# Four buffers with a semaphore each for gathered embedding rows in place of two, and row numbers computed over the ids in place

## The chip, the cores and the metric

The kernel runs on one core of a Trainium2 chip. The metric is device time in microseconds (us) of one execution. The time before is 1225.3 us, the median of three runs (1224.51 to 1225.45).

## The reference

For each of 1024 examples, 39 ids pick one row of 16 numbers out of each of 39 tables. That gives `x` of shape (1024, 39, 16). Three layers of pairwise products follow; then a small tower of three dense layers reads their sums and 16 dense features. Biases, the other tables and the third call are left out here:

```python
e = jnp.stack([tbl_0[ids[:, 0]], ..., tbl_38[ids[:, 38]]], axis=1)
h = x                                              # x is e
for i, (W, b) in enumerate(zip(Ws, bs)):
    z = jnp.einsum('bfd,bgd->bfgd', x, h)
    cur = relu(jnp.einsum('bfgd,fgl->bld', z, Wr) + b)
    h = cur[:, :64]; direct = cur[:, 64:]          # the last layer: all direct
z = jnp.concatenate(outs, axis=1).sum(-1)
y = relu(relu(concat(z, dense_ctx) @ W_top1 + b_top1) @ W_top2 + b_top2) @ W_top3
```

## The kernel before, in words

**Tiling.** The 1024 x 16 columns (example, dimension) are cut into 32 chunks of 512. The loop `blocks` runs over 8 blocks of 4 chunks (`QS = 4`); the last block is written out apart. In each chunk the three layers are lists of jobs (`JOBS`, L54). A job makes one or two tiles of products on VectorE (DVE), and TensorE (PE) contracts them into a PSUM bank of its layer. There are three kinds of job. A natural one (N) goes straight to PE in float32. The split kinds are cut in two float32r parts, `z_hi` (rounded on ScalarE, ACT, L480) and `z_lo` (the difference), and PE multiplies hi by hi, hi by lo and lo by hi weights (`contract`). For kind S, DVE makes the difference (L619); for kind Q, GpSimd (POOL) makes it (L419). There are nine Q jobs in a chunk, four in layer 1 and five in layer 2. "2Q2" is the Q job that begins at tile 2 and has 2 tiles.

**Order of a chunk.** All engines follow one order: layer 1 of chunk c (`0N2 2Q2 4N2 10S2 12Q2 14Q2 6S2 8N2 16S2 18Q2`), layer 0 of chunk c + 1 (`0N2 2S2 4N2 6N1`), layer 2 of chunk c (`0Q2 2N2 4N2 6Q2 8N2 10S2 12Q2 14Q2 16S2 18Q2`). Layer 0 of chunk 0 runs ahead of the loop with natural jobs alone. After the last job of layer 1, ACT writes `h_straight` (L490, L491), and DVE needs it for the first product of layer 2. Rings of 4, 2 and 4 buffers hold products of kind N, S and Q.

**How x comes in.** POOL turns ids into row numbers of one joined table by adding a base per table (`add_bases`, L382). Ten indirect DMAs of 128 rows (L396) gather a chunk into `emb` (two buffers, one semaphore `emb_in` each). From there the rows are stored to a DRAM array `x_rows` (`store_rows`, L266; six DMAs, semaphore `x_stored`). Then they are loaded again as `x_self`, as `x_shift` (four groups of three DMAs, `load_shift`, L302) for layer 0, and as `x_quad` (`load_quad`, L309) for layers 1 and 2. SP issues stores and loads; for chunks 0 and 1 ACT issues stores too (L469, L530). The DMA queue of SP holds the loads in the order in which they are issued.

**POOL's queue.** Ahead of the loop POOL issues the gathers of chunks 0, 1 and 2 (L407 to L413); for chunk 2 it first waits until chunk 0 is stored. In the loop, at the head of chunk c, `gather_rows(c + 3)` (L388) waits until chunk c + 1 is stored and copies the row numbers to `rows_now` (L391). Then come the nine `z_lo` differences, with the ten gathers of chunk c + 3 between them. What is queued behind the wait is so the first `z_lo` of the chunk:

```python
def gather_rows(c, q):
    wait_apart(pool, x_stored, X_STORE * (c - 1))
    nc.gpsimd.tensor_copy(rows_now[q % 2][:], ...).then_inc(rows_copied, 1)
    wait_apart(pool, rows_copied, c - 2)
...
    if more:
        gather_rows(c + 3, q + 3)
    split_lo(lo1[0], c, q)
```

Of the kernel before, what the change touches and what calls it, by code (L numbers as in the profile page):

```python
# [7 lines left out]
I32 = mybir.dt.int32  # L8
# [4 lines left out]
P = 128  # L13
B, F, D = 1024, 39, 16
# [80 lines left out]
def cin_tower(nc, ids, bases, table, dense_t, w_top1, b_top1, w_top2, b_top2, w_top3,  # L95
# [6 lines left out]
    with ExitStack() as ctx:  # L102
        def sb(name, shape, dt=F32):
            return ctx.enter_context(nc.sbuf_tensor(name, shape, dt))
# [4 lines left out]
        def sem(name):  # L109
            return ctx.enter_context(nc.semaphore(name))  # L110


        ids_all = sb("ids_all", [P, CHUNKS, GATHERS], I32)
        bases_sb = sb("bases_sb", [P, GATHERS], I32)
        rows_all = sb("rows_all", [P, CHUNKS, GATHERS], I32)
        rows_now = [sb(f"rows_now{i}", [P, GATHERS], I32) for i in range(2)]
        emb = [sb(f"emb{i}", [P, GATHERS * D]) for i in range(2)]
        x_self = sb("x_self", [P, CH])
        x_shift = sb("x_shift", [P, T0, CH])
        x_quad = [sb(f"x_quad{i}", [P, TX, CH]) for i in range(2)]  # L120
# [57 lines left out]
        w_split_made = sem("w_split_made")  # L178
        rows_made = sem("rows_made")
        rows_copied = sem("rows_copied")  # L180
        emb_in = [sem(f"emb_in{i}") for i in range(2)]
        x_stored = sem("x_stored")
        x_self_in = sem("x_self_in")
        x_shift_in = [sem(f"x_shift_in{g}") for g in range(len(SHIFT_ENDS))]
# [92 lines left out]

        @block.sync
        def _(sp):
            sp.dma_start(ids_all[:], ids).then_inc(ids_in, 16)  # L280
            sp.dma_start(bases_sb[:], bases).then_inc(ids_in, 16)
            sp.dma_start(w0_a, w0a).then_inc(w0_in, 16)
            sp.dma_start(w0_b, w0b).then_inc(w0_in, 16)
            for w, at, w_sem in ((w1, W_AT[1], w_in[0]), (w2, W_AT[2], w_in[1])):
                sp.dma_start(w_all[:, at:at + T1, :], w).then_inc(w_sem, 16)
            for i, b in enumerate((b0, b1, b2)):
                sp.dma_start(bias[i][:], b.rearrange("(p o) -> p o", o=1)).then_inc(small_in, 16)

            def emb_there(i, q):

                wait_apart(sp, emb_in[q % 2], 16 * GATHERS * (QS // 2 * i + q // 2 + 1))

            def store_x(c, q):
                store_rows(sp, c, q % 2, 0, F, range(FL))
                store_rows(sp, c, q % 2, F, XROWS, range(WRAPS))

            def load_self(c):
                for j in range(SPT):
                    rows = slice(j * F, (j + 1) * F)
                    sp.dma_start(x_self[rows], x_rows(0, [[1, F], [1, 1]], c)).then_inc(x_self_in, 16)  # L300

            def load_shift(c, g):  # L302
                t, end = spans(SHIFT_ENDS)[g]
                for j in range(SPT):
                    rows = slice(j * F, (j + 1) * F)
                    sp.dma_start(x_shift[rows, t:end].rearrange("p t n -> p (t n)"),
                                 x_rows(j * T0 + t, [[1, F], [1, end - t]], c)).then_inc(x_shift_in[g], 16)

            def load_quad(c, q, g):  # L309
                t, end = spans(QUAD_ENDS)[g]  # L310
                for k in range(QUADS):
                    sp.dma_start(x_quad[q % 2][k * R:(k + 1) * R, t:end].rearrange("p t n -> p (t n)"),
                                 x_rows(k * TX + t, [[0, R], [1, end - t]], c)).then_inc(x_quad_in[q % 2][g], 16)

            def load_top():

                for k in range(2):
                    sp.dma_start(wt1[:, k, :], w_top1[k * P:(k + 1) * P, :]).then_inc(top_in, 16)
                for g in range(QUADS):
                    sp.dma_start(wt1_dense[g], w_top1[2 * P:, :]).then_inc(top_in, 16)  # L320
                    sp.dma_start(dense[g], dense_t).then_inc(top_in, 16)
                sp.dma_start(wt2, w_top2.rearrange("(k p) n -> p k n", p=P)).then_inc(top_in, 16)
                sp.dma_start(wt3, w_top3).then_inc(top_in, 16)
                sp.dma_start(bt1, b_top1).then_inc(top_in, 16)
                sp.dma_start(bt2, b_top2).then_inc(top_in, 16)

            shift_parts, quad_parts = range(len(SHIFT_ENDS)), range(len(QUAD_ENDS))
            emb_there(0, 0)
            store_rows(sp, 0, 0, 0, F, (0, 1))
            store_rows(sp, 0, 0, F, XROWS, (0,))  # L330
            sp.wait_ge(x_stored, X_STORE)
            load_self(0)
            for g in shift_parts:
                load_shift(0, g)
            for g in quad_parts:
                load_quad(0, 0, g)
            for j in first_jobs:
                wait_made(sp, j, None)
            sp.wait_ge(x_stored, X_STORE * 2)
            load_self(1)  # L340
            for g in shift_parts:
                load_shift(1, g)
            sp.wait_ge(w0_made, 1)
            for g in quad_parts:
                load_quad(1, 1, g)

            def body(i, last):
                for q in range(QS):
                    c = i * QS + q
                    if last and q == QS - 1:  # L350
                        load_top()
                        break
                    two_on = not (last and q == QS - 2)
                    if two_on:
                        emb_there(i, q + 2)
                        store_x(c + 2, q)
                    for j in jobs0:
                        wait_made(sp, j, c)
                    if two_on:
                        wait_apart(sp, x_stored, X_STORE * (c + 3))  # L360
                        load_self(c + 2)
                        for g in shift_parts:
                            load_shift(c + 2, g)
                    for j in jobs2:
                        wait_made(sp, j, c)
                    if two_on:
                        for g in quad_parts:
                            load_quad(c + 2, q, g)

            blocks(sp, body)  # L370

            sp.wait_ge(ps_m_read, 2 * TOP)
            sp.dma_start(out.rearrange("b o -> o b"), y_sb).then_inc(out_stored, 16)
            sp.wait_ge(out_stored, 16)
# [3 lines left out]
        def _(pool):  # L378
# [2 lines left out]

            def add_bases(first, end):  # L382
                nc.gpsimd.tensor_tensor(
                    rows_all[:, first:end], ids_all[:, first:end],
                    bases_sb[:].rearrange("p (o m) -> p o m", o=1).broadcast_to([P, end - first, GATHERS]),
                    ALU.add).then_inc(rows_made, 1)

            def gather_rows(c, q):  # L388

                wait_apart(pool, x_stored, X_STORE * (c - 1))  # L390
                nc.gpsimd.tensor_copy(rows_now[q % 2][:], rows_all[:, bass.ds(c, 1), :].rearrange(  # L391
                    "p o m -> p (o m)")).then_inc(rows_copied, 1)
                wait_apart(pool, rows_copied, c - 2)
# [6 lines left out]

            def gather(q, first, end):
                for m in range(first, end):
                    gather_piece(rows_now[q % 2][:, m:m + 1], q % 2, m)

            add_bases(0, 3)
            pool.wait_ge(rows_made, 1)
            for c in range(3):  # L407
                if c == 2:
                    wait_apart(pool, x_stored, X_STORE)
                for m in range(GATHERS):  # L410
                    gather_piece(rows_all[:, c, m:m + 1], c % 2, m)
                if c == 0:
                    add_bases(3, CHUNKS)  # L413
            pool.wait_ge(rows_made, 2)
# [10 lines left out]
            def body(i, last):  # L425
                for q in range(QS):
                    c = i * QS + q
                    more = not (last and q + 3 >= QS)
                    if more:
                        gather_rows(c + 3, q + 3)  # L430
                    split_lo(lo1[0], c, q)
                    if more:
                        gather(q + 3, 0, 1)
                    split_lo(lo1[1], c, q)
                    split_lo(lo1[2], c, q)
                    if more:
                        gather(q + 3, 1, 4)
                    split_lo(lo1[3], c, q)
                    if more:
                        gather(q + 3, 4, 8)  # L440
                    split_lo(lo2[0], c, q)
                    split_lo(lo2[1], c, q)
                    if more:
                        gather(q + 3, 8, 9)
                    split_lo(lo2[2], c, q)
                    split_lo(lo2[3], c, q)
                    split_lo(lo2[4], c, q)
                    if more:
                        gather(q + 3, 9, GATHERS)
# [423 lines left out]
```

## Time and profile before

| | |
|---|---|
| median of three runs | 1225.3 us |
| the profiled execution's own time | 1225.15 us |
| its span in the profile | 1223.3 us |
| PE busy / DVE / ACT / POOL, share of the span | 97% / 92% / 68% / 82% |
| mean granted TensorE clock | 0.994 of full speed |
| instructions on PE / DVE / ACT / POOL | 4054 / 1043 / 1021 / 643 |

The span runs from the first to the last instruction that the profiler recorded; the execution's own time holds 1.85 us more around it. Engines overlap, so the shares do not add up. Starts of instructions are counted in us from the start of the span. The granted clock is 1.00 at 2.4 GHz and 0.50 at 1.2 GHz. A row's "[5.80 <-DMA ...]" is the idle time of that engine before the row and what ended it.

### The profile page before, as it was taken

How to read it: one execution, taken by the hardware profiler on the slowest of the kernel's cores; microseconds unless marked ns; L12 is line 12 of the kernel's file. 1: busy time of each engine (PE TensorE's matmuls, PEld its weight loads, DVE VectorE, ACT ScalarE, POOL GpSimd, SP SyncE). 2: the span in 40 equal slices, each digit the busy share in tenths (PEclk: the TensorE clock that was granted, in tenths of full speed). 3: DMA queues.
4: the chain of work that ended last, by engine and by line, in shares of the span. 5: the costliest groups of instructions: out<-in, count | busy, mean ns of one | idle time of the engine just before them, and what ended most of it. 6: DMA issues, size and time to landing. Idle time of an engine off the chain costs nothing.

```text
span 1223.3 us, 17533 instructions
## 1 busy us (share of the span) xinstructions
PE 1182.7 (97%) x4054; PEld 762.6 (62%) x4054; DVE 1127.3 (92%) x1043; ACT 836.8 (68%) x1021; POOL 997.5 (82%) x643
## 2 busy tenths in 40 slices
PE   0699999999999999999999999999999999999999
PEld 0366666666666666666666666666666666666653
DVE  3699999999999999999999999999999999999960
ACT  2477766777776677777667777766777776677752
POOL 6688888888888888888888888888888888866640
PEclk9799999999999999999999999999999999999999
DMA  6886565576556556655655665565566556556200
GB/s 188 183 190 140 119 148 122 129 155 149 115 123 140 124 127 152 152 118 120 142 124 125 155 151 120 120 140 124 123 153 153 120 122 138 128 119 148 48 1 1
DMA packets 119953, 157.44 MB, mean 129 GB/s; under 512 B 82251, under 2 KB 88011, under 8 KB 111446
## 3 DMA queue, kind: packets, MB, share of 16 engines
q1 hardware_dynamic: 106694, 154.06, 54.3%
q0 software_dynamic: 10240, 2.64, 2.8%
q10 hardware_dynamic: 2960, 0.18, 0.2%
q14 instruction: 50, 0.41, 0.1%
q8 instruction: 9, 0.15, 0.1%
HBM read 152.93 MB, written 3.87 MB: 128 GB/s over the span
## 4 chain that ended last, share of the span: by engine, by line
PE 96%; DMA 1%; POOL 1%; issue 1%; ACT 0%; DVE 0%; ACTq 0%; SPq 0%; POOLq 0%
PE ps_layer L700 93%; PE self_ps L734 1%; POOL emb L396 1%; DMA x_rows<-emb 1%; PE h_straight L734 1%; PE h_turned L734 1%; PE ps_layer L734 1%; POOL z_lo L419 0%; ACTq L272 0%; DMA x_self<-x_rows 0%; DMA emb<-table,rows_all 0%; DMA bases_sb<-bases 0%; ACT h_turned L498 0%; ACT h_straight L491 0%; DVE z_pool L612 0%
## 5 line engine op out<-in xcount | busy, mean ns | idle before, releaser
L419 POOL TENSOR_TENSOR z_lo<-z_pool,z_hi 128x1024 fp32r<-128x1024 f32 x288 | 684.8, 2394 | 107.0 <-ACT z_hi L480 95.1
L700 PE MATMUL ps_layer<-z_nat,w_all 128*128 128x512 f32 (+1 forms) x1092 | 510.4, 597 | 32.0 <-DVE z_nat L612 32.0
L700 PE MATMUL ps_layer<-z_hi,w_hi 128*128 128x512 f32 (+1 forms) x958 | 469.6, 490 | 0.0
L700 PE MATMUL ps_layer<-z_hi,w_lo 128*128 128x512 f32 (+1 forms) x958 | 379.1, 396 | 0.0
L480 ACT ACTIVATE z_hi<-z_pool 128x1024 fp32r<-128x1024 f32 x288 | 303.4, 1053 | 81.7 <-DVE z_pool L612 70.1
L700 PEld LDWEIGHTS ps_layer<-z_nat,w_all 128*128 128x128 f32 (+1 forms) x1092 | 207.9, 191 | 210.1 <-issue 183.8
L396 POOL DMA_INDIRECT emb<-table,rows_now x290 | 276.7, 954 | 66.5 <-issue 59.4
L480 ACT ACTIVATE z_hi<-z_ps 128x1024 fp32r<-128x1024 f32 (+1 forms) x191 | 196.0, 1026 | 195.9 <-DVE z_ps L612 184.9
L700 PE MATMUL ps_layer<-z_lo,w_hi 128*128 128x512 f32 (+1 forms) x958 | 302.2, 396 | 6.4 <-POOL z_lo L419 6.4
L619 DVE TENSOR_TENSOR z_lo<-z_ps,z_hi 128x1024 fp32r<-128x1024 f32 (+1 forms) x191 | 233.7, 1224 | 5.0 <-ACT z_hi L480 5.0
L700 PEld LDWEIGHTS ps_layer<-z_hi,w_hi 128*128 128x128 f32 (+1 forms) x958 | 180.9, 189 | 88.3 <-issue 53.4
L700 PEld LDWEIGHTS ps_layer<-z_hi,w_lo 128*128 128x128 f32 (+1 forms) x958 | 180.9, 189 | 87.2 <-issue 53.2
L612 DVE TENSOR_TENSOR z_nat<-x_quad,h_straight 128x1024 f32<-128x1024 f32 x192 | 230.3, 1213 | 4.5 <-DMA x_quad<-x_rows 4.5
L612 DVE TENSOR_TENSOR z_pool<-x_quad,h_turned 128x1024 f32<-128x1024 f32 x192 | 232.9, 1213 | 0.0
L700 PEld LDWEIGHTS ps_layer<-z_lo,w_hi 128*128 128x128 f32 (+1 forms) x958 | 179.5, 189 | 51.5 <-POOL z_lo L419 7.3
L498 ACT ACTIVATE h_turned<-ps_layer,bias 32x512 f32<-32x512 f32 x256 | 164.9, 644 | 4.1
L612 DVE TENSOR_TENSOR z_ps<-x_quad,h_turned 128x1024 f32<-128x1024 f32 x128 | 156.4, 1222 | 0.0
L612 DVE TENSOR_TENSOR z_pool<-x_quad,h_straight 128x1024 f32<-128x1024 f32 x96 | 116.8, 1217 | 28.1 <-ACT h_straight L491 28.1
L612 DVE TENSOR_TENSOR z_nat<-x_shift,self_ps 117x1024 f32<-117x1024 f32 (+1 forms) x97 | 100.5, 1036 | 7.9 <-issue 4.5
L490 ACT ACTIVATE h_straight<-ps_layer,bias 64x512 f32<-64x512 f32 x64 | 41.5, 648 | 54.9 <-PE ps_layer L700 54.1
L642 DVE TENSOR_REDUCE sum<-r 128x512 f32 (+1 forms) x66 | 44.8, 678 | 4.7 <-ACT r L514 4.7
L491 ACT ACTIVATE h_straight<-ps_layer,bias 64x512 f32<-64x512 f32 x64 | 41.7, 652 | 0.8
(49 smaller groups left out, 278.6 us busy)
## 6 DMA issues: line engine op xcount, KB each, us to landing
x_quad<-x_rows SPq DMA_DIRECT2D x256, 256.0 KB, 4.7
x_shift<-x_rows SPq DMA_DIRECT2D x288, 156.0 KB
x_quad<-x_rows SPq DMA_DIRECT2D x128, 128.0 KB
x_self<-x_rows SPq DMA_DIRECT2D x96, 78.0 KB
x_shift<-x_rows SPq DMA_DIRECT2D x96, 78.0 KB
emb<-table,rows_now POOLq DMA_INDIRECT x290
x_rows<-emb SPq DMA_DIRECT2D x153, 20.0 KB
w_all<-w SPq DMA_DIRECT2D x2, 1280.0 KB, 9.2
```

The lines of the kernel that those rows point to most:

```text
L396: nc.gpsimd.indirect_dma_start(out=emb[slot][:, m * D:(m + 1) * D], out_offset=None, in_=table, in_offset=bass.IndirectOffsetOnAxis(ap=row ...
L419: nc.gpsimd.tensor_tensor(part(z_lo, job, c, q), z_of(job, c, q), part(z_hi, job, c, q).bitcast(F32), ALU.subtract).then_inc(lo_made[PSPLI ...
L480: nc.scalar.activation(part(z_hi, job, c, q), z_of(job, c, q), ACT.Copy).then_inc(hi_made[kind], 1)
L490: nc.scalar.activation(h[0][0:H, :], ps[layer][0:H, :], ACT.Relu, bias=bias[layer][0:H, :])
L491: nc.scalar.activation(h[0][H:P, :], ps[layer][0:H, :], ACT.Relu, bias=bias[layer][0:H, :]).then_inc(h_made[layer], 1)
L498: relu = nc.scalar.activation(h[1][k * R:(k + 1) * R, :], ps[layer][g, :], ACT.Relu, bias=bias[layer][g, :])
L612: nc.vector.tensor_tensor(z_of(job, c, q), x, h.rearrange("p (o n) -> p o n", o=1).broadcast_to([job.parts, job.n, CH]), ALU.mult).then_in ...
L619: nc.vector.tensor_tensor(part(z_lo, job, c, q), z_of(job, c, q), part(z_hi, job, c, q).bitcast(F32), ALU.subtract).then_inc(lo_made[DSPLI ...
L642: nc.vector.tensor_reduce(total[:, bass.ds(c * BC, BC)], r[:].rearrange("p (b d) -> p b d", d=D), mybir.AxisListType.X, ALU.add).then_inc( ...
L700: return nc.tensor.matmul(ps[bank][:], w[0:rows, at + t, :], v[0:rows, t, :], start=first and j is jobs[0] and t == 0, stop=last and j is ...
L734: mm = nc.tensor.matmul(top_bank(n)[0:w.shape[-1], :], w, v, start=first and k == 0, stop=last and k == len(terms) - 1)
```

## The change

`ids_all` goes; the ids are loaded into `rows_all`, and `add_bases` adds the bases in place. `emb` and `emb_in` become four (one for each chunk of a block) in place of two. The gathers of chunk 2 ahead of the loop no longer wait. `gather_rows` for chunk c + 3 now waits until chunk c (before: chunk c + 1) is stored, and also until the gathers of chunk c + 1 have landed. The slots in the stores and waits of SP follow the new count.

```diff
--- before.py
+++ after.py
@@ -110,11 +110,10 @@
             return ctx.enter_context(nc.semaphore(name))
 
 
-        ids_all = sb("ids_all", [P, CHUNKS, GATHERS], I32)
         bases_sb = sb("bases_sb", [P, GATHERS], I32)
         rows_all = sb("rows_all", [P, CHUNKS, GATHERS], I32)
         rows_now = [sb(f"rows_now{i}", [P, GATHERS], I32) for i in range(2)]
-        emb = [sb(f"emb{i}", [P, GATHERS * D]) for i in range(2)]
+        emb = [sb(f"emb{i}", [P, GATHERS * D]) for i in range(QS)]
         x_self = sb("x_self", [P, CH])
         x_shift = sb("x_shift", [P, T0, CH])
         x_quad = [sb(f"x_quad{i}", [P, TX, CH]) for i in range(2)]
@@ -178,7 +177,7 @@
         w_split_made = sem("w_split_made")
         rows_made = sem("rows_made")
         rows_copied = sem("rows_copied")
-        emb_in = [sem(f"emb_in{i}") for i in range(2)]
+        emb_in = [sem(f"emb_in{i}") for i in range(QS)]
         x_stored = sem("x_stored")
         x_self_in = sem("x_self_in")
         x_shift_in = [sem(f"x_shift_in{g}") for g in range(len(SHIFT_ENDS))]
@@ -277,7 +276,7 @@
 
         @block.sync
         def _(sp):
-            sp.dma_start(ids_all[:], ids).then_inc(ids_in, 16)
+            sp.dma_start(rows_all[:], ids).then_inc(ids_in, 16)
             sp.dma_start(bases_sb[:], bases).then_inc(ids_in, 16)
             sp.dma_start(w0_a, w0a).then_inc(w0_in, 16)
             sp.dma_start(w0_b, w0b).then_inc(w0_in, 16)
@@ -288,11 +287,11 @@
 
             def emb_there(i, q):
 
-                wait_apart(sp, emb_in[q % 2], 16 * GATHERS * (QS // 2 * i + q // 2 + 1))
+                wait_apart(sp, emb_in[q % QS], 16 * GATHERS * (i + q // QS + 1))
 
             def store_x(c, q):
-                store_rows(sp, c, q % 2, 0, F, range(FL))
-                store_rows(sp, c, q % 2, F, XROWS, range(WRAPS))
+                store_rows(sp, c, q % QS, 0, F, range(FL))
+                store_rows(sp, c, q % QS, F, XROWS, range(WRAPS))
 
             def load_self(c):
                 for j in range(SPT):
@@ -353,7 +352,7 @@
                     two_on = not (last and q == QS - 2)
                     if two_on:
                         emb_there(i, q + 2)
-                        store_x(c + 2, q)
+                        store_x(c + 2, q + 2)
                     for j in jobs0:
                         wait_made(sp, j, c)
                     if two_on:
@@ -381,13 +380,14 @@
 
             def add_bases(first, end):
                 nc.gpsimd.tensor_tensor(
-                    rows_all[:, first:end], ids_all[:, first:end],
+                    rows_all[:, first:end], rows_all[:, first:end],
                     bases_sb[:].rearrange("p (o m) -> p o m", o=1).broadcast_to([P, end - first, GATHERS]),
                     ALU.add).then_inc(rows_made, 1)
 
-            def gather_rows(c, q):
-
-                wait_apart(pool, x_stored, X_STORE * (c - 1))
+            def gather_rows(i, c, q):
+
+                wait_apart(pool, x_stored, X_STORE * (c - 2))
+                wait_apart(pool, emb_in[(q - 2) % QS], 16 * GATHERS * (i + (q - 2) // QS + 1))
                 nc.gpsimd.tensor_copy(rows_now[q % 2][:], rows_all[:, bass.ds(c, 1), :].rearrange(
                     "p o m -> p (o m)")).then_inc(rows_copied, 1)
                 wait_apart(pool, rows_copied, c - 2)
@@ -400,15 +400,13 @@
 
             def gather(q, first, end):
                 for m in range(first, end):
-                    gather_piece(rows_now[q % 2][:, m:m + 1], q % 2, m)
+                    gather_piece(rows_now[q % 2][:, m:m + 1], q % QS, m)
 
             add_bases(0, 3)
             pool.wait_ge(rows_made, 1)
             for c in range(3):
-                if c == 2:
-                    wait_apart(pool, x_stored, X_STORE)
                 for m in range(GATHERS):
-                    gather_piece(rows_all[:, c, m:m + 1], c % 2, m)
+                    gather_piece(rows_all[:, c, m:m + 1], c, m)
                 if c == 0:
                     add_bases(3, CHUNKS)
             pool.wait_ge(rows_made, 2)
@@ -427,7 +425,7 @@
                     c = i * QS + q
                     more = not (last and q + 3 >= QS)
                     if more:
-                        gather_rows(c + 3, q + 3)
+                        gather_rows(i, c + 3, q + 3)
                     split_lo(lo1[0], c, q)
                     if more:
                         gather(q + 3, 0, 1)
```

## Rows read from the trace of the kernel before

**Rows 1.** Page, busy us (share of the span) and instructions of each engine.
```profile
PE 1182.7 (97%) x4054; PEld 762.6 (62%) x4054; DVE 1127.3 (92%) x1043; ACT 836.8 (68%) x1021; POOL 997.5 (82%) x643
```

**Rows 2.** Chain that ended last, in order of time: start us, us, what.
```profile
41.65 6.26 DMA x_rows<-emb
...
48.70 2.37 POOL z_lo L419
...
51.12 1119.25 PE ps_layer L700 x3890
```

**Rows 3.** Waits, whole span: engine, line, waited for, us in total, times, longest.
```profile
POOL rows_now L391 <- DMA x_rows<-emb: 5.8, 1, 5.8
...
PE ps_layer L700 <- POOL z_lo L419: 6.4, 2, 5.7
```

**Rows 4.** Waits from 80 to 1160 us (no row of PE is among them).
```profile
POOL z_lo L419 <- ACT z_hi L480: 79.4, 69, 5.9
```

**Rows 5.** Timeline of POOL, 0 to 80 us: start, us, engine, line, what [idle before].
```profile
41.42 0.94 POOL L396 DMA_INDIRECT emb<-table,rows_all  x1 [0.30 <-issue]
...
52.22 4.67 POOL L419 TENSOR_TENSOR z_lo<-z_pool,z_hi 128x1024 fp32r<-128x1024 f32 x2
...
60.53 2.38 POOL L419 TENSOR_TENSOR z_lo<-z_pool,z_hi 128x1024 fp32r<-128x1024 f32 x1
...
69.59 2.38 POOL L419 TENSOR_TENSOR z_lo<-z_pool,z_hi 128x1024 fp32r<-128x1024 f32 x1 [1.82 <-ACT z_hi L480]
```

**Rows 6.** Timeline of ACT and its DMA issues, 38 to 70 us.
```profile
38.39 0.95 ACTq L272 DMA_DIRECT2D x_rows<-emb  x2
...
42.49 1.06 ACT L480 ACTIVATE z_hi<-z_pool 128x1024 fp32r<-128x1024 f32 x1 [2.32 <-issue]
...
65.75 0.65 ACT L490 ACTIVATE h_straight<-ps_layer,bias 64x512 f32<-64x512 f32 x1 [3.08 <-PE ps_layer L700]
...
68.35 1.06 ACT L480 ACTIVATE z_hi<-z_pool 128x1024 fp32r<-128x1024 f32 x1 [1.29 <-DVE z_pool L612]
```

**Rows 7.** Timeline of DVE, 52 to 68 us.
```profile
52.80 1.21 DVE L612 TENSOR_TENSOR z_pool<-x_quad,h_turned 128x1024 f32<-128x1024 f32 x1
...
58.12 1.23 DVE L619 TENSOR_TENSOR z_lo<-z_ps,z_hi 128x1024 fp32r<-128x1024 f32 x1 [4.11 <-ACT z_hi L480]
...
61.53 1.21 DVE L612 TENSOR_TENSOR z_nat<-x_shift,self_ps 117x1024 f32<-117x1024 f32 x1
...
67.09 1.22 DVE L612 TENSOR_TENSOR z_pool<-x_quad,h_straight 128x1024 f32<-128x1024 f32 x1 [2.57 <-ACT h_straight L491]
```

**Rows 8.** Timeline of PE, 56 to 135 us.
```profile
65.08 0.63 PE L700 MATMUL ps_layer<-z_lo,w_hi 128*128 128x512 f32 x2
65.55 1.88 PE L700 MATMUL ps_layer<-z_nat,w_all 117*128 117x512 f32 x4
...
72.17 0.63 PE L700 MATMUL ps_layer<-z_lo,w_hi 128*128 128x512 f32 x2
...
88.86 0.63 PE L700 MATMUL ps_layer<-z_lo,w_hi 128*128 128x512 f32 x2
...
101.19 1.88 PE L700 MATMUL ps_layer<-z_nat,w_all 117*128 117x512 f32 x4
```

**Rows 9.** Stretches: us, busy PE, PEld, DVE, ACT, POOL, clock, DMA share, GB/s.
```profile
46.00:48.40 2.40, 0.00 (x0) 0.00 (x0) 2.40 (x4) 1.11 (x2) 0.19 (x1) 1.00 0.02 1
...
55.25:56.00 0.75, 0.75 (x4) 0.50 (x3) 0.00 (x0) 0.00 (x0) 0.75 (x1) 0.99 1.08 216
48.50:56.60 8.10, 5.48 (x12) 3.14 (x13) 5.51 (x6) 2.15 (x3) 7.73 (x4) 0.58 0.79 207
```

**Rows 10.** Timeline of SP's DMA issues, 0 to 80 us.
```profile
49.10 4.92 SPq L306 DMA_DIRECT2D x_shift<-x_rows  x12
```

**Rows 11.** Page, DMA queues: packets, MB, share of 16 engines' span.
```profile
q0 software_dynamic: 10240, 2.64, 2.8%
```

**Rows 12.** Waits of SP's queue, 80 to 1160 us: us in total, times, longest.
```profile
SPq L236 <- DMA emb<-table,rows_now: 162.2, 23, 7.5
```

## Prediction

> **What bounds the kernel now.** I read the shares of the engines first, then the chain that ended last, then the waits, then the timelines around the one place that the waits point to. PE is busy for 97% of the span [rows 1]. The chain says more: from 51.12 on, PE runs for 1119.25 us without handing over to anything [rows 2], and no wait of PE is listed between 80 and 1160 us [rows 4]. POOL has room there, since it waits 79.4 us in all for ACT [rows 4]. So no work taken off another engine in the loop can pay. Only what makes PE's unbroken run begin earlier, or speeds up its first microseconds, can.
>
> What the run waits for stands in three rows of the chain: the stores of chunk 1 land at 41.65 + 6.26 = 47.91, POOL makes its first `z_lo` from 48.70 to 51.07, and PE starts at 51.12 [rows 2]. POOL was idle for 5.8 us ahead of this, with only "DMA x_rows<-emb" as the reason, and PE idle for 5.7 us behind it [rows 3]. That is the head wait of `gather_rows(3)`: POOL wants chunk 1 stored, because the gathers of chunk 3 would overwrite its buffer. The `z_lo` queued behind the wait has nothing to do with that buffer.
>
> **The change part by part.**
>
> *The head wait.* After the change POOL wants chunk 0 stored and the gathers of chunk 1 landed. Chunk 0's x is long in use by then. ACT's own stores of chunk 1 wait for the same gathers and start at 38.39 [rows 6], so neither holds POOL at 42.36, when its last gather is issued (41.42 + 0.94) [rows 5]. The copy of the row numbers fits in the next microsecond. The last thing to come is then `z_hi`, at 42.49 + 1.06 = 43.55 [rows 6]. I put `z_lo` at 43.60 to 45.97 (2.37 us as before) and PE at 46.02: 5.10 us earlier. PE had work until 51.12 - 5.7 = 45.4 [rows 2, 3], so it idles 0.6 us instead of 5.7.
>
> *The clock.* In the idle stretch the granted clock stays at 1.00 to 48.40; over 48.50 to 56.60 its mean is 0.58, and from 55.25 on it is 0.99 [rows 9]. So it fell to half at about 48.45, late in the idle time, and 6.8 us at 0.50 and 1.3 us at 1.00 make that mean. PE's first 4.1 us of the run were at half clock. With PE back at 46.02 there is nothing for it to fall in. The price: the jobs from the first `z_lo` to the end of layer 1 took 65.55 - 51.12 = 14.43 us in chunk 0 and 101.19 - 88.86 = 12.33 us in chunk 1 [rows 2, 8], a difference of 2.10 us. PE would end layer 1 at 58.35, which is 7.20 us earlier. POOL allows just that. It shifts by 5.10, so its fourth `z_lo` (60.53 + 2.38) is ready at 57.81 [rows 5], and PE asks for it at 65.08 - 7.20 = 57.88 [rows 8].
>
> *What is late next.* The loads of `x_shift` for chunk 1 do not move. They need chunk 1 stored and are issued from 49.10 on [rows 10]. DVE's third product of layer 0 (at 61.53 before [rows 7]) needs the third group. Ahead of its end lie three `x_self` loads of 78 KiB and nine loads of 156 KiB (39 rows, two tiles of 2 KiB each), 1.68 MB together. At the 207 GB/s of 48.50 to 56.60 [rows 9] that takes 8.1 us, to 56.6. A landing comes later than its bytes: DMA share was down to 0.02 from 46.0 on [rows 9], and yet the stores counted as landed only at 47.91 [rows 2], 1.9 us later. That puts the third group at 58.5 (an estimate). Gathers of chunk 3 that now fall among these loads add a little: 2.8% of the span for 320 gathers [rows 11] is 0.11 us each, for two more of them 0.2 us. So 58.7.
>
> DVE would be there earlier. It was free at 52.80 + 1.21 and then stood 4.11 us for a `z_hi` whose buffer PE gave back late [rows 7]. With PE ahead this wait goes, and the third product could start at 61.53 - 4.11 = 57.42. It starts at 58.7. From there to the first product of layer 2 are 67.09 - 2.57 - 61.53 = 2.99 us of DVE work [rows 7], so that product starts at 61.7, 5.4 us earlier. `h_straight` no longer holds it (65.75 - 7.20 plus two writes of 0.65, about 59.9 [rows 6]). Behind it hang ACT's `z_hi` (68.35 [rows 6]) and POOL's `z_lo` (69.59 + 2.38 = 71.97 [rows 5]), which PE took at 72.17 [rows 8] with 0.2 us to spare. Moved by 5.4, this `z_lo` lets PE go on 5.6 us earlier than before; PE idles 1.6 us for it. From then on every engine runs its old order, 5.6 us earlier.
>
> *Ends.* If `x_shift` did not matter the gain would be 7.2; if it landed 1 us later than I put it, 4.6. I keep 5.6, as the estimate follows the actual bytes of that stretch.
>
> *The rest costs nothing.* The dropped wait of chunk 2's gathers never held: they go out one after the other with 0.30 us between them [rows 5]. The looser store wait in the loop changes nothing, as POOL waits there for ACT alone [rows 4]. The second wait adds two instructions to POOL's queue in 29 chunks. Below nothing they cannot be. At most I take the 0.30 us of a gather's issue [rows 5], 8.7 us in all, and the 79.4 us for ACT cover it [rows 4]; without that cover the gain would be gone. Bases added in place, the two larger buffer lists and the loads and gathers themselves are the same instructions and bytes as before: no term.
>
> **Sum.** The profiled execution took 1225.15 us, 1.85 more than its span. 1225.15 - 5.6 = 1219.55; its median lies 0.15 higher, so 1219.7 us. A change of 0.2% (2.5 us) is about what a measurement can tell from none.
>
> **Rivals.**
>
> (a) *The loads land in time*, and PE keeps all 7.2 us: 1218.1. For it: the landing is estimated to a microsecond only. Against it: 1.3 us are missing. Chance 0.10.
>
> (b) *The clock is still at half at 46*, so only the 5.1 us of the wait come: 1220.2, with `x_shift` no longer holding anything up. Against it stands the 1.00 at 46.00 to 48.40 [rows 9]. Chance 0.15. The Trainium skill (TensorE: Matmul & The Clock Gate, Part 1: The HAM clock gate) says that the monitor is not started with the kernel, so that the moment of the rise differs from run to run; by that rule the changed kernel could meet the half clock here, and the sum would be that of (b). No second run in these rows shows how much it moves.
>
> (c) *`x_shift` lands still later* (59.7 or more), as the earlier gathers cost more than their share: 1220.7 to 1222. Chance 0.04.
>
> (d) *Nothing moves*, since another wait holds POOL to about 48: the new one, if chunk 1's gathers landed late. 1225.3. ACT's start at 38.39 speaks against it [rows 6]. Chance 0.08.
>
> (e) *Slower.* The new wait holds POOL at the head of each chunk, ahead of the chunk's first `z_lo`. SP's queue does wait for gathers, 162.2 us in 23 waits, 7.05 each [rows 12]. If POOL stood so long in 29 chunks, less the 2.6 us per chunk that it has (79.4 in about 30), it would be 29 x 4.4 = 128 us, about 1348 us in all with the gain at the start. It decides only once gathers have not landed about a chunk (1119.25 / 32 = 35 us) after they were issued, because POOL waits for those of chunk c + 1, issued two chunks back. The longest wait of SP is 7.5. Chance 0.04.
>
> **Numbers.** The forecast has 0.59. Faster: 0.59 + 0.10 + 0.15 + 0.04 = 0.88; same 0.08; slower 0.04. The range takes in (a), (b) and most of (c), with half a microsecond of spread between runs: 1217.6 to 1221.5.
>
> **What would show it.** In the profile after: no wait of POOL's copy for `x_rows`; the first `z_lo` at 43.6 and PE's at 46.0; clock 1.00 from 46 through 56; DVE's 4.11 us gone, in its place a wait of some 1.3 us for "DMA x_shift"; then a wait of PE of 1 to 2 us for POOL's first `z_lo` of layer 2. I am wrong if the first `z_lo` still stands near 48, if the clock is at 0.50 after 46, or if new waits of POOL turn up in the loop.

## The result and the profile after

The changed kernel takes 1219.55 us (median of six runs, 1219.19 to 1221.24) where the kernel before takes 1224.99: ratio 0.9959, 95% interval 0.9946 to 0.9972. That is 5.4 us less; 1219.7 was forecast. The profiled execution, which the rows below show, was the slowest of the six: 1221.24 us, with a span of 1219.4. So its rows show a gain of 3.9 us only, and why it is not 5.4 can be read in them.

The chain that ended last in the profile after (start us, us, what), to be read beside [rows 2]:

```profile
41.51 6.53 DMA x_rows<-emb
52.54 7.62 DMA x_shift<-x_rows
60.27 1.01 DVE z_nat L610
...
63.22 1.14 DVE z_pool L610
64.38 1.06 ACT z_hi L478
65.63 2.38 POOL z_lo L417
68.05 1098.40 PE ps_layer L698 x3824
```

The stores of chunk 1 are still on it, from 41.51 to 48.04. But they now go on into the `x_shift` load of chunk 1, and from there over DVE, ACT and POOL to PE's first `z_lo` of layer 2, where PE's unbroken run begins (68.05, where it was 72.17 before [rows 8]).

POOL's timeline after, beside [rows 5]:

```profile
42.61 0.20 POOL L391 COPY rows_now<-rows_all 128x10 int32 x1
43.92 2.38 POOL L417 TENSOR_TENSOR z_lo<-z_pool,z_hi 128x1024 fp32r<-128x1024 f32 x1 [1.11 <-ACT z_hi L478]
...
65.62 2.38 POOL L417 TENSOR_TENSOR z_lo<-z_pool,z_hi 128x1024 fp32r<-128x1024 f32 x1 [2.49 <-ACT z_hi L478]
```

The copy follows the last gather at once. The first `z_lo` waits 1.11 us for `z_hi` and for nothing else; it came at 48.70 before.

DVE's timeline after, beside [rows 7]:

```profile
53.03 1.21 DVE L610 TENSOR_TENSOR z_pool<-x_quad,h_turned 128x1024 f32<-128x1024 f32 x1
54.21 1.22 DVE L617 TENSOR_TENSOR z_lo<-z_ps,z_hi 128x1024 fp32r<-128x1024 f32 x1
...
60.27 1.22 DVE L610 TENSOR_TENSOR z_nat<-x_shift,self_ps 117x1024 f32<-117x1024 f32 x1 [2.37 <-DMA x_shift<-x_rows]
```

The 4.11 us ahead of DVE's `z_lo` are gone. In their place stand 2.37 us ahead of the third product of layer 0.

PE's timeline after, beside [rows 8]:

```profile
46.36 0.72 PE L698 MATMUL ps_layer<-z_lo,w_hi 128*128 128x512 f32 x2 [1.02 <-POOL z_lo L417]
...
58.89 1.88 PE L698 MATMUL ps_layer<-z_nat,w_all 117*128 117x512 f32 x4
...
62.68 0.73 PE L698 MATMUL ps_layer<-z_lo,w_hi 117*128 117x512 f32 x2 [0.98 <-DVE z_lo L617]
...
68.05 0.72 PE L698 MATMUL ps_layer<-z_lo,w_hi 128*128 128x512 f32 x2 [1.14 <-POOL z_lo L417]
```

PE ends layer 1 at 58.89 in place of 65.55, 6.66 us earlier. By 68.05 only 4.12 us of this lead are left: most of the rest goes into two stops, 0.98 us at 62.68 and 1.14 us at 68.05. Both hang on the product at 60.27.

Stretches after, columns as in [rows 9]:

```profile
46.00:48.40 2.40, 2.04 (x7) 1.24 (x7) 2.40 (x3) 1.13 (x2) 2.23 (x3) 1.00 0.07 5
48.50:56.60 8.10, 8.10 (x32) 5.75 (x31) 8.06 (x9) 4.41 (x5) 7.31 (x6) 1.00 0.77 187
```

PE is busy without a break and the clock is at 1.00 (mean 0.58 before). The DMA engines moved 187 GB/s in this stretch, where 207 had been the rate before. The waits from 80 to 1155 us, beside [rows 4]: POOL has the same wait for ACT (79.4 before), and none of PE or for stores is listed.

```profile
POOL z_lo L417 <- ACT z_hi L478: 79.9, 69, 5.9
```

### The profile page after: what moved, and what is told of

Its sections match the earlier page's. It is cut to its first block, busy times and chain, and to the rows that moved or that the text cites. A ratio compares the mean times of both kernels' runs of the same rounds, so it can differ in the third digit from the quotient of the medians.

```text
span 1219.4 us, 17568 instructions
## 1 busy us (share of the span) xinstructions
PE 1181.8 (97%) x4054; PEld 761.7 (62%) x4054; DVE 1127.4 (92%) x1043; ACT 837.2 (69%) x1021; POOL 997.9 (82%) x643
## 4 chain that ended last, share of the span: by engine, by line
PE 94%; DMA 2%; POOL 1%; issue 1%; ACT 1%; SPq 0%; DVE 0%; ACTq 0%; DVEq 0%; POOLq 0%
PE ps_layer L698 92%; PE self_ps L732 1%; POOL emb L396 1%; DMA x_rows<-emb 1%; DMA x_shift<-x_rows 1%; PE h_straight L732 1%; PE h_turned L732 1%; PE ps_layer L732 1%; POOL z_lo L417 0%; SPq L305 0%; DVE z_nat L610 0%; DVE z_pool L610 0%; DMA emb<-table,rows_all 0%; ACT z_hi L478 0%; DMA bases_sb<-bases 0%
```

## The experiments

All comparisons are with the kernel before in the same job (median 1225.07 to 1225.26); the ratio is given with its 95% interval.

**The changed kernel again (e1, e11).**

> The changed kernel once more, to see how far its start moves from run to run. My theory (the head wait gives 5.1 us, the kept clock 2.1 us, and the landing of the third x_shift group of chunk 1 takes some of it back): about 1219.5 us, 5.5 under the kernel before, and whatever this profile's span is, it follows from one row: the span is shorter than 1223.3 by as much as PE's first z_lo matmul of layer 2 stands ahead of 72.17. With the third group landing near 58.5 that is 5.6 us, with 60.3 as in the first profile of the changed kernel about 4. Rival (the spread comes from the loop or the tail): the span and that row do not go together.

> The changed kernel in the same job, for the comparison with the other two: 1219.6. Its span should again be 1151.2 us plus the start of PE's first z_lo matmul of layer 2, as in all ten profiles so far (1151.05 to 1151.35).

Measured: 1219.96 us (ratio 0.9962, 0.9948 to 0.9975) and 1220.16 (0.9957, 0.9943 to 0.9971). One row does account for each span. This table holds all profiles; the last column is the span less the start of PE's first `z_lo` matmul of layer 2:

| kernel | span | PE's first `z_lo` of layer 2 | difference |
|---|---|---|---|
| before | 1223.3 | 72.17 | 1151.1 |
| changed, first profile | 1219.4 | 68.05 | 1151.4 |
| changed again (e1) | 1217.7 | 66.59 | 1151.1 |
| changed again (e11) | 1218.3 | 67.24 | 1151.1 |
| store wait back (e2) | 1222.8 | 71.75 | 1151.1 |
| first z_lo ahead of the wait (e3) | 1219.0 | 67.82 | 1151.2 |
| short x_shift loads (e4) | 1216.1 | 64.90 | 1151.2 |
| stores on SP (e5, e10) | 1216.5, 1218.7 | 65.18, 67.40 | 1151.3, 1151.3 |
| clock kept (e6) | 1220.4 | 69.28 | 1151.1 |
| five waits (e7) | 1217.5 | 66.25 | 1151.3 |
| x_shift late (e8) | 1220.0 | 68.80 | 1151.2 |
| three z_lo first (e9) | 1239.5 | 67.55 | 1172.0 |
| two buffers (e12) | 1217.9 | 66.56 | 1151.3 |

All but e9 take 1151.1 to 1151.4 us from there on. So neither the change nor these experiments did anything to the loop or the tail, and what is to be explained lies ahead of 72 us.

**The store wait put back (e2).**

```diff
-                wait_apart(pool, x_stored, X_STORE * (c - 2))
+                wait_apart(pool, x_stored, X_STORE * (c - 1))
```

> The changed kernel with one edit: gather_rows again waits until chunk c + 1 is stored. Four buffers, four semaphores, the wait for landed gathers and the in-place bases stay. My theory (only the place up to which POOL waits ahead of chunk 0's first z_lo counts): 1225 us, as the kernel before; first z_lo at 48.7, PE at 51.1, clock at half until 55. Rival (the buffers, or apart semaphores, pay by themselves): 1219.5 to 1222.

Measured: 1225.04 us, ratio 1.0001 (0.9992 to 1.0010). POOL's timeline and a stretch of it:

```profile
47.66 0.19 POOL L391 COPY rows_now<-rows_all 128x10 int32 x1 [5.36 <-DMA x_rows<-emb]
```

```profile
48.50:51.00 2.50, 0.39 (x1) 0.39 (x2) 2.50 (x4) 2.34 (x4) 2.35 (x2) 0.50 0.70 207
```

Wait and half clock are back, and with them the whole time. The four buffers, their semaphores, the added wait and the bases added in place cost and bring nothing by themselves, to within 0.1%.

**The first z_lo ahead of the wait, two buffers (e3).** The kernel before with

```diff
-                    if more:
-                        gather_rows(c + 3, q + 3)
                     split_lo(lo1[0], c, q)
                     if more:
+                        gather_rows(c + 3, q + 3)
```

> The kernel before, two buffers, with one edit: POOL makes the first z_lo of each chunk ahead of gather_rows and its wait. My theory: the first z_lo is at 43.6 as in the changed kernel, PE goes on at 46.0 at full clock; the wait now stands ahead of the second z_lo, which comes at 49.7 to 52.1 where PE wants it at 50.6, the third ends at 54.5 where PE wants it at about 53.6, and the fourth at 60.6. Layer 1 ends about 4.4 us earlier than before, and POOL, late by the gathers behind the fourth, costs 0.4 more: gain 4.0, about 1221.0 us. Rival (four buffers are what pays): no gain, 1225. Second rival (x_shift alone decides): as the changed kernel, 1219.5.

Measured: 1221.43 us, ratio 0.9971 (0.9961 to 0.9982), a gain of 3.7. PE's timeline:

```profile
45.76 0.73 PE L699 MATMUL ps_layer<-z_lo,w_hi 128*128 128x512 f32 x2 [1.37 <-POOL z_lo L419]
...
52.14 0.73 PE L699 MATMUL ps_layer<-z_lo,w_hi 128*128 128x512 f32 x2 [1.61 <-POOL z_lo L419]
54.48 0.73 PE L699 MATMUL ps_layer<-z_lo,w_hi 128*128 128x512 f32 x2 [0.68 <-POOL z_lo L419]
```

The first stop is short, the second and third are the ones foretold. Most of the gain comes with two buffers.

**Short x_shift loads (e4)**, in `load_shift(1, g)` for the third and fourth group (the DRAM side, shortened to match, is left out here):

```diff
-                    rows = slice(j * F, (j + 1) * F)
+                    rows = slice(j * F, j * F + 1)
```

> The changed kernel; the loads of the third and fourth x_shift groups of chunk 1 bring one row in place of 39, so chunk 1's layer 0 works on left-over rows in the rest. My theory (the landing of these loads takes back part of the gain): DVE's third product of layer 0 waits no more and starts at 57.4, its first product of layer 2 at 60.4, 6.7 us earlier than before, and PE gains 6.9 us: 1218.1 us, 1.4 under the changed kernel or more where that one's loads land late. Rival (the gap to 7.2 has another cause): 1219.5, as the changed kernel. Second rival (the clock gives nothing): not under 1219.9.

Measured: 1218.57 us, ratio 0.9956 (0.9942 to 0.9969), 1.4 under e1 in the same job. The medians differ as foretold, though the runs of the two overlap (1217.88 to 1221.68 against 1219.55 to 1220.56). DVE's third product and POOL's first `z_lo` of layer 2:

```profile
56.80 1.22 DVE L617 TENSOR_TENSOR z_nat<-x_shift,self_ps 117x1024 f32<-117x1024 f32 x1
```

```profile
62.45 2.39 POOL L424 TENSOR_TENSOR z_lo<-z_pool,z_hi 128x1024 fp32r<-128x1024 f32 x1
```

DVE waits no more. POOL's `z_lo` follows its gathers without a gap and ends at 62.45 + 2.39 = 64.84, and PE takes it at 64.90 (table): POOL now sets PE's start.

**x_shift made late (e8).**

```diff
+                if g == 2:
+                    for j in range(SPT):
+                        sp.dma_start(spare[j * F:(j + 1) * F],
+                                     x_rows(j * T0 + 4, [[1, F], [1, 2]], 1)).then_inc(spare_in, 16)
                 load_shift(1, g)
```

> The changed kernel; ahead of the third x_shift group of chunk 1 SP issues three transfers of the same size that nobody needs (0.48 MB into a spare DRAM tensor). My theory (the landing of that group sets PE's lead): at about 207 GB/s it lands 2.3 us later, DVE's first product of layer 2 starts that much later, and the run takes 2 to 2.5 us longer than the changed kernel: about 1222. Rival (PE's lead is set by POOL or ACT): under 0.5 us more.

Measured: 1221.81 us, ratio 0.9975 (0.9966 to 0.9985), 2.4 us over e7 in the same job, which runs as the changed kernel does. DVE's timeline:

```profile
61.01 1.22 DVE L617 TENSOR_TENSOR z_nat<-x_shift,self_ps 117x1024 f32<-117x1024 f32 x1 [3.14 <-DMA x_shift<-x_rows]
```

e4 and e8 together show that this landing sets how much of the gain is kept.

**The clock kept by other matmuls (e6).** The kernel before, with the first block of PE written out and, in chunk 0 ahead of the first wait for `z_lo`:

```diff
+                        if type(c) is int and c == 0 and j is jobs1[1]:
+                            for _ in range(20):
+                                nc.tensor.matmul(ps[2][:], w_hi[0:rows, s, :], hi[0:rows, 0, :], start=True, stop=True)
                         pe.wait_ge(lo_made[j.kind], ...)
```

> The kernel before; PE's first block of chunks is written out, and in chunk 0, between the hi matmuls of its first Q job and the wait for z_lo, PE does 20 matmuls more into a bank that nobody reads then. This fills PE's 5.7 us of idle time to about 50.1 and moves no wait. My theory (2.1 us of the gain are the clock): PE still starts its first z_lo matmul at 51.1, but at clock 1.00; layer 1 ends 2.1 us earlier and so does the run: 1222.9. Rival (the half clock costs nothing, as something else is late anyway): 1225.

Measured: 1223.24 us, ratio 0.9986 (0.9977 to 0.9995), 1.8 us less. A stretch, and PE's first `z_lo` matmul and its first one behind layer 1:

```profile
48.50:51.00 2.50, 2.39 (x10) 1.50 (x9) 2.50 (x4) 1.37 (x3) 2.34 (x2) 1.00 0.75 219
```

```profile
50.06 0.72 PE L700 MATMUL ps_layer<-z_lo,w_hi 128*128 128x512 f32 x2
...
62.58 1.88 PE L700 MATMUL ps_layer<-z_nat,w_all 117*128 117x512 f32 x4
```

POOL still waits for the stores ahead of its first `z_lo` (5.14 us in this profile, 5.80 before). From there to the end of layer 1 PE takes 12.52 us at full clock, where it took 14.43: 1.91 us for the clock alone. That PE's first block is written out does nothing that shows: from its first `z_lo` of layer 2 on the table has the 1151.1 us of the kernel before.

**Five waits (e7)**: the new wait stands five times.

> The changed kernel; the wait for landed gathers in gather_rows stands there five times, eight more instructions on POOL's queue in each of 29 chunks. My theory (POOL's own waits for ACT cover the added wait): 1219.7, no change. Rival (what the added wait costs is part of the gap between 7.2 and the measured gain): at 0.05 us an instruction 8 x 29 x 0.05 = 11.6 us on POOL, and a part of that on the whole, 1221 to 1231.

Measured: 1219.45 us, ratio 0.9959 (0.9945 to 0.9973): no cost. POOL's timeline shows why:

```profile
113.82 0.95 POOL L397 DMA_INDIRECT emb<-table,rows_now  x1 [0.16 <-issue]
114.79 0.20 POOL L392 COPY rows_now<-rows_all 128x10 int32 x1
```

The copy starts 0.02 us after the end of the gather ahead of the waits. In 28 chunks of the loop this gap is 0.02 us at most with five waits, and 0.01 us with one: waits that are already met take POOL no time that can be seen.

**Chunk 1's stores on SP (e5, e10)**: `emb_there(0, 1)` and `store_x(1, 1)` behind SP's loads of chunk 0, and ACT's stores left out.

> The changed kernel with the six stores of chunk 1 issued by SP, behind its loads of chunk 0, in place of ACT. SP is free then, and ACT's z_hi no longer stands behind the issues. My theory (what is left of the start is the chain from chunk 1's gathers over its stores to the third x_shift group): the six issues take 2 us in place of 4, the stores land about 46, x_shift's third group about 56.6, and DVE's third product (ready at 57.4) waits no more; the first z_lo comes about 0.5 us earlier too, as z_hi does. Gain over the changed kernel 1.5 to 2.2 us: about 1217.5. Rival (the stores land when the DMA engines have worked off the loads of chunk 0, whoever issues them): 1219.5, or worse by up to 1 us where the earlier stores hold up x_quad of chunk 0, for which DVE waits 4 us already.

> The kernel with chunk 1's stores on SP once more, as its profile (third product of layer 0 at 57.4) and its median did not agree. If the stores on SP help, its median is 1 us or more under the changed kernel's in the same job (1218.5 against 1219.6). Rival (the stores land when chunk 0's loads are worked off, 8.5 to 9 us behind DVE's first x_quad product in every profile so far, whoever issues them): no difference over 0.5 us.

Measured: 1220.03 (ratio 0.9960, 0.9946 to 0.9973) and 1220.40 us (0.9957, 0.9944 to 0.9971), where e7, which runs as the changed kernel does, has 1219.45 and e11 1220.16 in the same jobs: my theory fell. POOL's first `z_lo` did come earlier (42.75 and 42.89 in place of 43.92), and that brought nothing either. SP's timeline in e5 and, second, in e10:

```profile
46.64 1.16 SPq L299 DMA_DIRECT2D x_self<-x_rows  x3
```

```profile
48.06 1.16 SPq L299 DMA_DIRECT2D x_self<-x_rows  x3
```

The loads behind the stores start at 46.6 and 48.1 here, and from 46.8 to 48.3 in the other profiles. In e5 and e10 that is 8.5 and 9.1 us after DVE's first `x_quad` product (38.13, 38.99), with ACT's stores 8.5 to 9.1 (7.9 in e2). So who issues the stores does not decide when they land, as far as two profiles can tell; that it is the loads of chunk 0 ahead of them fits this, but was not tried.

**Three z_lo first (e9) and two buffers (e12).** e9 is the kernel before with `gather_rows`, wait and copy included, behind the third `z_lo`. e12 has the copy at the head of the chunk and only the wait there:

```diff
-                wait_apart(pool, x_stored, X_STORE * (c - 1))
+                wait_apart(pool, emb_in[q % 2], 16 * GATHERS * (QS // 2 * i + (q - 2) // 2 + 1))
...
                     split_lo(lo1[1], c, q)
                     split_lo(lo1[2], c, q)
                     if more:
-                        gather(q + 3, 1, 4)
+                        wait_apart(pool, x_stored, X_STORE * (c + 2))
+                        gather(q + 3, 0, 4)
```

> The kernel before, with its two buffers and its own wait; gather_rows and its first gather stand behind the third z_lo of a chunk in place of ahead of the first. My theory (four buffers pay only because they take the wait from ahead of the first three z_lo): in chunk 0 the three end at about 46.0, 48.4 and 50.7, the stores of chunk 1 have landed by then, the fourth ends near 58.6, 0.7 us late for PE, which the wait for x_shift covers; all else as in the changed kernel: 1219.6. Rival (two buffers cost something in the loop): over 1220.5, with waits of POOL for stores in the loop.

> The kernel before with two buffers; the copy of the row numbers stays at the head of the chunk, behind a wait for the gathers of two chunks ago, and only the wait for the stores moves, with the first gather, behind the third z_lo. My theory (the 15 us that the last kernel lost are the copy's 0.2 us and the 0.8 us from the copy to the first gather, which stood ahead of the fourth z_lo in every chunk, more than the 0.9 us that it has to spare): with the copy back at the head the loop is as before, 1151.2 us from PE's first z_lo of layer 2 to the end, and the start as in the changed kernel: 1219.6 to 1220.4. Rival (the loss is the moved first gather, or the wait for the stores in the loop): 1225 to 1240.

Measured: e9 1240.36 us, ratio 1.0121 (1.0106 to 1.0137); e12 1219.68, ratio 0.9954 (0.9940 to 0.9967). In e9 the start came out as foretold (67.55 in the table) and the loop lost 20.8 us. Its waits from 80 to 1155 us:

```profile
PEld ps_layer L697 <- POOL z_lo L419: 30.2, 56, 1.0
POOL emb L396 <- POOL rows_now L391: 22.6, 28, 0.8
PE ps_layer L697 <- POOL z_lo L419: 7.9, 28, 0.6
```

and its fourth `z_lo` in two chunks that follow each other:

```profile
94.16 2.42 POOL L419 TENSOR_TENSOR z_lo<-z_pool,z_hi 128x1024 fp32r<-128x1024 f32 x1
...
130.51 2.41 POOL L419 TENSOR_TENSOR z_lo<-z_pool,z_hi 128x1024 fp32r<-128x1024 f32 x1
```

A chunk takes 36.35 us, where it took 35.66 in the kernel before (from the copy at 84.92 to the next at 120.58). The first gather stands 0.8 us behind the copy that makes its row numbers. With the copy at the head, a `z_lo` covers this; between the third `z_lo` and the gathers nothing does, and PE (28 waits) and its weight loads (PEld, 56) wait for a `z_lo` in every chunk. No wait of POOL for stores is listed, so that was not the cause. e12 takes the copy back to the head, and the loop has its 1151.3 us again, with the whole gain and two buffers.

## Why the prediction was right, point by point

- **The bound and the head wait**: right. e2 puts that one wait back and has the time before; all the rest of the change is worth nothing within 0.1%. The first `z_lo` was put at 43.60 and PE at 46.02; they came at 43.92 and 46.36. Rival (d), another wait holding POOL to about 48, did not come about.
- **The clock**: right, priced a little high. 2.10 us were reckoned; e6 gained 1.8 by it alone, and its jobs to the end of layer 1 took 1.91 less. The 12.33 us taken from chunk 1 were 12.53 in the first profile (46.36 to 58.89). With PE's start 0.34 us late, its lead at the end of layer 1 was therefore 6.66 us and not 7.20. Rival (b) did not come about: 46.00 to 48.40 is at 1.00 in each profile of the changed kernel. It was not far off: in e9 and e12, which start much alike, the same stretch has 0.88 and 0.93. The Trainium skill (TensorE: Matmul & The Clock Gate, Part 1: The HAM clock gate) has the moment of the rise differ from run to run; the profiles agree. The stretch 42.40 to 46.00 has clock 0.95 in e5 and 0.63 in e10, which are the same kernel. Worked out from these means the rise moved by 2.3 us, though PE's start into layer 1 moved by 0.85 only (39.41 and 40.26):

```profile
42.40:46.00 3.60, 2.38 (x8) 1.31 (x8) 3.60 (x4) 2.09 (x2) 3.11 (x3) 0.95 0.67 81
```

```profile
42.40:46.00 3.60, 3.60 (x9) 2.00 (x9) 3.60 (x4) 2.09 (x3) 3.10 (x3) 0.63 0.91 145
```

- **What is late next**: the right transfer, put somewhat too early. The third `x_shift` group let DVE go at 60.27, 58.80 and 59.46 in the three profiles of the changed kernel (58.47 in e7); 58.7 was forecast. So rival (a) did not come about, as DVE waited each time. The first profile is rival (c) by its number, a landing of 59.7 or more (that the gathers made it so is not shown), and the two others lie nearer the forecast. The term that was mis-sized is the rate: 207 GB/s was taken from the kernel before, and the three profiles have 187, 201 and 196 in the same stretch. In the prediction's sum these rates give 59.6, 59.0 and 59.2: over half of what the first and the third profile are late by. The rest, and why the rate differs from one execution to the next, stay open.
- **PE's stops**: one of 1.6 us at layer 2 was forecast; it took 1.14, 0.88 and 1.14 us. There can be two: DVE's `z_lo` of layer 0 is queued behind the late product, and PE waits for it first (0.98 us in the first profile). This step was missed; it does not change the sum, since the second stop is set by the same product.
- **The rest costs nothing**: right in the result (e2, e7; no wait of rival (e) turned up), wrong in its reason. The prediction covered up to 8.7 us of POOL's added wait with the 79.4 us that POOL idles for ACT in the loop. There was nothing to cover: e7 shows that the waits take no time. And the idle time would not have been a sure cover: e9 puts 1.0 us, the copy and the gap behind it, between the third and the fourth `z_lo` of 28 chunks, 28 us in all, and loses 20.8, though POOL idled 83.0 us for ACT there.
- **The sum**: 5.6 us forecast, 5.4 measured (4.95 and 5.15 in e11 and e1). That the times agree to 0.15 us is in part luck: the landing that sets the gain moved by 1.5 us between profiles, and the forecast had it near the early end.

## What to carry to other kernels

Where a wait guards a buffer, look at what is queued behind it on the same engine: here a product stood behind it that had nothing to do with the buffer. More buffers take such a wait away, and so does moving the wait behind that work (e12), without memory. Before adding up the gain of a wait removed, ask of each input of the next stages when it lands; and read an engine's slack at the place where an instruction is added, not from its idle time in all.

## What the runs showed of the hardware that was not expected

- The landing of one and the same group of loads moved from 58.80 over 59.46 to 60.27 between profiles of one kernel, and the time of the profiled execution with it (1219.55, 1220.16 and 1221.24 us).
- An indirect DMA behind a copy on the same engine that makes its row numbers starts 0.8 us after the copy's end (22.6 us in 28 chunks in e9), where 0.30 us stand between two such DMAs [rows 5].
- Issuing six stores from a queue that had nothing else to do did not make the run shorter, and the loads that wait for them started at 46.6 and 48.1, much as in the other profiles (e5, e10).
- Four more waits that were already met, eight instructions, took POOL 0.02 us at most in each chunk (e7).
